# Experts picked by register from weights in SBUF, in place of gathered weights

### What is the reference?

```python
xn = _layernorm(x)
# attention: 16 heads of 16, rotary q and k, causal softmax
q = apply_rope((xn @ Wq + bq).reshape(B, S, H, D), cos, sin)
k = apply_rope((xn @ Wk + bk).reshape(B, S, H, D), cos, sin)
v = (xn @ Wv + bv).reshape(B, S, H, D)
attn = softmax(where(causal, -inf, einsum('bshd,bthd->bhst', q, k) / sqrt(D)))
a = einsum('bhst,bthd->bshd', attn, v).reshape(B, S, E) @ Wo + bo
# experts
scores = sqrt(softplus(xt @ gate_w.T))
_, idx = top_k(scores + gate_b, 2)
cw = per-expert weight of each token, taken from scores at idx
for e in range(8):
    y = y + (cw[:, e, None] * silu(xt @ w1[e].T) * (xt @ w3[e].T)) @ w2[e].T
z = (silu(xt @ sw1.T) * (xt @ sw3.T)) @ sw2.T
out = x + a + (y + z).reshape(Bx, Sx, D)
```

### Which lines change?

The weights of all experts stay in SBUF (`w_13`, and `w_2r`, which is filled by way of HBM), and TensorE's matmuls address the expert of a block by a register. VectorE packs the 23 owners as octal digits into three words; TensorE loads them after the attention and takes each digit out by shift and mask. The gathers of weights, and the writes of `rows` that they read, are gone. The clearing of `xs` is issued by SyncE in four pieces, at units 5 to 8, in place of one transfer by ScalarE's queue; GpSimd waits for all four before its first scatter. It issues two scatters a unit in place of three transfers. The tiles of loaded rows (`xs_s`) lie in `work` instead of over `w_13`. `ORDER` is the same on both sides: one shared pair comes first. Cut to its core:

```diff
-            sp.dma_start(w_13s[:, :, :, :], w13[:, :, :, EXPERTS * INTER:]).then_inc(shared_in, 16)
...
+            sp.wait_ge(vg_ready, BATCH)
+            sp.wait_ge(zero_set, 1)
             for u in range(ROWS_FIRST, UNITS_A):
                 top_away(u)
+                if u < ROWS_FIRST + 4:
+                    lo = (u - ROWS_FIRST) * 6
+                    nb = min(6, BLOCKS - lo)
+                    sp.dma_start(xs[lo * P:(lo + nb) * P, :].rearrange("(n p) d -> p n d", p=P),
+                                 zero[:, :].unsqueeze(1).to_broadcast([P, nb, DIM])).then_inc(xs_zero, 16)
+                if u == ROWS_FIRST + 5:
+                    sp.dma_start(flat_2[:, :].rearrange("(j p) d -> p j d", p=P), w2).then_inc(flat_out, 16)
+                if u == ROWS_FIRST + 8:
+                    sp.wait_ge(flat_out, 16)
+                    sp.dma_start(w_2r, flat_2[0:FLAT, :].rearrange("(e k i) d -> i (e k) d", e=CWC, k=2)).then_inc(shared_in, 16)
...
             sp.wait_ge(scattered, 16 * 2 * TILES)
-            sp.wait_ge(squares_done, 2 * CWC)
+            for e in range(2):
+                sp.wait_ge(turned_out[e], 16 * BATCH)
...
-            moves = iter([(scatter, n) for n in range(2 * TILES)] + [(weights, n) for n in range(BLOCKS)])
+            sent = 0
...
-                    pool.wait_ge(xs_zero, 16)
+                    pool.wait_ge(xs_zero, 16 * 4)
                 if u > RANK_AT:
-                    for _ in range(3):
-                        move, n = next(moves)
-                        move(n)
-            for move, n in moves:
-                move(n)
+                    for n in range(sent, min(sent + 2, 2 * TILES)):
+                        scatter(n)
+                    sent += 2
...
-            act.dma_start(xs[:, :].rearrange("(n p) d -> p n d", p=P),
-                          zero[:, :].unsqueeze(1).to_broadcast([P, BLOCKS, DIM])).then_inc(xs_zero, 16)
...
-                if u >= 1:
-                    by_expert(u - 1)
...
-                dve.tensor_scalar(rows_at[:, :], owners[:, 1, :], float(P), row_ids[:, :], ALU.mult, ALU.add).then_inc(owners_done, 1)
+                step(dve.tensor_tensor(digits[:, :, :], owners[:, 1, :].rearrange("p (g i) -> p g i", i=DIGITS), powers[:, :, :], ALU.mult))
+                step(dve.tensor_reduce(ends_of[:, 0, 0:3], digits[:, :, :], AX.X, ALU.add))
+                dve.tensor_copy(packed[:, :], ends_of[:, 0, 0:3]).then_inc(owners_done, 1)
...
-                    pe.wait_ge(weights_in[n], 16 * blocks_of(w))
                 for i in range(blocks_of(w)):
+                    expert = expert_of(2 * n + i) if kind == ROUTED else EXPERTS
...
-                                weight = weights_of(2 * n + i)[:, 0:KT2 * UPC].rearrange("p (m k i) -> p m k i", m=2, k=KT2)[:, :, k, :]
+                                weight = w_13[:, :, k, bass.ds(expert * INTER, INTER)]
...
-                                weight = weights_of(2 * n + i)[0:HR, KT2 * UPC + k * DIM:KT2 * UPC + (k + 1) * DIM]
+                                weight = w_2r[:, bass.ds(expert, 1), k, :].rearrange("p e d -> p (e d)")
...
+            pe.wait_ge(owners_done, 1)
+            owner_words = [pe.value_load(packed[0:1, n:n + 1], min_val=0, max_val=EXPERTS ** DIGITS - 1) for n in range(3)]
+
+            def expert_of(b):
+
+                return pe.snap((owner_words[b // DIGITS] >> (3 * (b % DIGITS))) & (EXPERTS - 1), min_val=0, max_val=EXPERTS - 1)
+
```

More of the change, by code:

```diff
@@ L21 @@
 SLOTS = BLOCKS * P
-ROW = KT2 * UPC + 2 * DIM
+DIGITS = 8
+NUMBERS = 3 * DIGITS
 FLAT = (EXPERTS + 1) * INTER
@@ L84, in moe_attention_block @@
         w_13 = sb("w_13", [P, 2, KT2, FLAT], BF16)
-        w_13s = sb("w_13s", [P, 2, KT2, INTER], BF16)
-        w_2s = sb("w_2s", [HR, 2, DIM], BF16)
         b_v = sb("b_v", [P, DIM])[:, :]
@@ L102, in moe_attention_block @@
         lower = sb("lower", [P, EXPERTS, EXPERTS])
-        numbers = sb("numbers", [P, BLOCKS])
-        row_ids = sb("row_ids", [P, 1])
+        numbers = sb("numbers", [P, NUMBERS])
+        powers = sb("powers", [P, 3, DIGITS])
+        digits = sb("digits", [P, 3, DIGITS])
+        packed = sb("packed", [P, 3], I32)
         sq_out = sb("sq_out", [P, KT2, INTER], BF16)
@@ L122, in moe_attention_block @@
         ends_of = sb("ends_of", [P, EXPERTS, EXPERTS])
-        owners = sb("owners", [P, 3, BLOCKS])
-        owned = sb("owned", [P, 2, BLOCKS, EXPERTS])
-        rows_at = sb("rows_at", [P, BLOCKS], I32)
+        owners = sb("owners", [P, 2, NUMBERS])
+        owned = sb("owned", [P, 2, NUMBERS, EXPERTS])
         lengths = sb("lengths", [P, 2, CWC])
@@ L128, in moe_attention_block @@
         bound = sb("bound", [P, 4, CWC])
-        block_scale = sb("block_scale", [P, BLOCKS])
+        block_scale = sb("block_scale", [P, NUMBERS])
         weighed = sb("weighed", [P, 2 * TILES, EXPERTS])
@@ L154, in moe_attention_block @@
         ys = nc.dram_tensor("ys", (SLOTS, DIM), F32)
-        rows = nc.dram_tensor("rows", (EXPERTS * P, ROW), BF16)
         flat_2 = nc.dram_tensor("flat_2", (JT * P, DIM), BF16)
[L158 to L171, removed]
+        xs_s = work[:, 0:XS * 2 * DIM].rearrange("p (r n d) -> p r n d", r=XS, n=2)
+        w_2r = work[0:HR, WORK // 2:WORK // 2 + CWC * DIM].bitcast(BF16).rearrange("p (e k d) -> p e k d", e=CWC, k=2)
         parts_s = sb("parts_s", [P, 2, 2, KT2, 2, P], FP16)
@@ L198, in moe_attention_block @@
         flat_out = sem("flat_out")
-        rows_out = sem("rows_out")
         numbers_set = sem("numbers_set")
@@ L211, in moe_attention_block @@
         scattered = sem("scattered")
-        weights_in = [sem(f"weights_in{n}") for n in range(PAIRS)]
         xs_in = [sem(f"xs_in{n}") for n in range(XS)]
@@ L485, in scatter @@
                                         xn[:, t, :], None).then_inc(scattered, 16)
[L487 to L500, removed]
             def gather(n):
@@ L510, in _ @@
                                pattern=[[1, P]], channel_multiplier=-1).then_inc(tri_set, 1)
-            pool.iota(numbers[:, :], pattern=[[1, BLOCKS]], base=0, channel_multiplier=0,
+            pool.iota(numbers[:, :], pattern=[[1, NUMBERS]], base=0, channel_multiplier=0,
                       allow_small_or_imprecise_dtypes=True).then_inc(numbers_set, 1)
-            pool.iota(row_ids[:, :], pattern=[[0, 1]], base=0, channel_multiplier=1,
-                      allow_small_or_imprecise_dtypes=True).then_inc(numbers_set, 1)
+            for i in range(DIGITS):
+                pool.memset(powers[:, :, i:i + 1], float(EXPERTS ** i)).then_inc(numbers_set, 1)
             step(pool.memset(lower[:, :, :], 1.0))
@@ L533, in _ @@
                     pool.wait_ge(norm_done, TILES)
-                    pool.wait_ge(xs_zero, 16)
+                    pool.wait_ge(xs_zero, 16 * 4)
                 if u > RANK_AT:
-                    for _ in range(3):
-                        move, n = next(moves)
-                        move(n)
-            for move, n in moves:
-                move(n)
+                    for n in range(sent, min(sent + 2, 2 * TILES)):
+                        scatter(n)
+                    sent += 2
+            assert sent >= 2 * TILES
             for n in range(YS):
@@ L621, in o_out @@
                 act.activation(o_c[:, u % BACK, :].rearrange("p (s t) -> p s t", s=2), src, ACT.Copy).then_inc(o_out_done, 1)
-            act.wait_ge(zero_set, 1)
-            act.dma_start(xs[:, :].rearrange("(n p) d -> p n d", p=P),
-                          zero[:, :].unsqueeze(1).to_broadcast([P, BLOCKS, DIM])).then_inc(xs_zero, 16)
             act.wait_ge(experts_in, 16)
[L628 to L647, removed]
             def square(n):
@@ L720, in y_out @@
                                ACT.Copy).then_inc(ys_read, 1)
-            act.wait_ge(shared_in, 16 * 2)
+            act.wait_ge(shared_in, 16)
             act.wait_ge(scales_set, 2)
-            act.activation(w_2s[:, :, :], w_2s[:, :, :], ACT.Copy, scale=bound[0:HR, 3, EXPERTS:CWC]).then_inc(w2_scaled, 1)
+            act.activation(w_2r[:, EXPERTS], w_2r[:, EXPERTS], ACT.Copy, scale=bound[0:HR, 3, EXPERTS:CWC]).then_inc(w2_scaled, 1)
             o_out(UNITS_A - 2, ps[:, 6, 0:SEQ].rearrange("p (s t) -> p s t", s=2))
-            tanh(0)
+            if ORDER[0][0] == SHARED:
+                tanh(0)
             o_out(UNITS_A - 1, ps[:, 5, 0:SEQ].rearrange("p (s t) -> p s t", s=2))
+            x_high(0)
+            if ORDER[0][0] == ROUTED:
+                tanh(0)
             x_high(1)
@@ L890, in starts_of @@
                 step(dve.tensor_copy(blocks, nblocks[:, 1, :]))
-                dve.wait_ge(numbers_set, 3)
+                dve.wait_ge(numbers_set, 2 + DIGITS)
                 step(dve.tensor_tensor(ends_of[:, :, :], lower[:, :, :], blocks.unsqueeze(1).to_broadcast([P, EXPERTS, EXPERTS]), ALU.mult))
@@ L896, in owners_of @@
             def owners_of():
-                wide = [P, BLOCKS, EXPERTS]
+                wide = [P, NUMBERS, EXPERTS]
```

(25 more changed lines are left out.)

### What does the profiler show before the change?

The page is one execution under the profiler, slowest core; times in us unless marked ns, Lnnn a source line. Parts: engine busy times, 40 slices in busy tenths (PEclk is TensorE's granted clock), DMA queues, the critical chain, the costliest instruction groups (busy, mean ns, idle before and its releaser), DMA issues.

```text
span 201.1 us, 4290 instructions
## 1 busy us (share of the span) xinstructions
PE 164.2 (82%) x1585; PEld 118.2 (59%) x1585; DVE 128.0 (64%) x330; ACT 90.4 (45%) x184; POOL 105.1 (52%) x156
## 2 busy tenths in 40 slices
PE   7889998999399897899887799489999998994000
PEld 2468886555166565666555577268888886683000
DVE  2879888697346787977541532467888885746351
ACT  6692220332137765867544334243776765510000
POOL 6344733950624322588888888877710000077770
PEclk9999999999759999999999556999999999999555
DMA  4981496694939933234222279789996233225552
GB/s 118 383 326 39 127 171 127 148 172 143 348 124 251 172 73 76 78 90 142 96 90 87 79 210 330 217 281 337 304 372 205 96 108 104 78 81 156 154 160 78
DMA packets 29161, 33.83 MB, mean 168 GB/s; under 512 B 8165, under 2 KB 25749, under 8 KB 29013
## 3 DMA queue, kind: packets, MB, share of 16 engines
q1 hardware_dynamic: 14048, 15.59, 27.5%
q0 software_dynamic: 3376, 11.36, 17.4%
q10 hardware_dynamic: 11717, 6.61, 12.0%
HBM read 21.82 MB, written 14.61 MB: 181 GB/s over the span
## 4 chain that ended last, share of the span: by engine, by line
PE 45%; POOL 26%; issue 9%; DMA 9%; DVE 6%; ACT 2%; POOLq 1%; SPq 1%; ACTq 0%
POOL xs L484 7%; PE ps L1269 7%; PE ps L1102 7%; POOL p_t L505 7%; PE ps L1148 7%; POOL p_t L448 5%; DMA qk<-top_c 5%; PE ps L1309 5%; POOL work L499 4%; PE ps L1112 4%; PE ps L1283 3%; PE ps L1135 2%; PE ps L1247 2%; PE ps L1176 2%; PE ps L1220 2%
## 5 line engine op out<-in xcount | busy, mean ns | idle before, releaser
L613 ACT ACTIVATE p_t<-ps 128x768 f32<-128x768 f32 x32 | 25.8, 807 | 34.6 <-PE ps L1158 34.6
L1158 PE MATMUL ps<-qk 32*128 32x256 f32 (+1 forms) x256 | 33.9, 388 | 0.0
L448 POOL TENSOR_SCALAR_AFFINE_SELECT p_t<-p_t 128x512 f32<-128x512 f32 x32 | 20.1, 644 | 24.5 <-ACT p_t L613 24.3
L505 POOL DMA_INDIRECT p_t<-ys,dest x16 | 15.1, 947 | 33.7 <-DMA ys<-p_t 29.1
L1148 PE MATMUL ps<-qk 32*128 32x128 f32 (+1 forms) x256 | 31.0, 362 | 0.0
L1158 PEld LDWEIGHTS ps<-qk 32*128 32x128 f32 x256 | 24.8, 209 | 3.7 <-issue 2.1
L808 DVE TENSOR_REDUCE top<-ps 128x2 f32<-128x256 f32 x32 | 13.5, 423 | 19.7 <-PE ps L1148 19.4
L1148 PEld LDWEIGHTS ps<-qk 32*128 32x128 f32 x256 | 17.5, 193 | 7.5 <-issue 7.5
L809 DVE TENSOR_REDUCE top<-ps 128x2 f32<-128x512 f32 x32 | 21.8, 680 | 0.0
L1220 PE MATMUL ps<-p_t,v_pad 128*32 128x128 f32 x384 | 15.5, 300 | 6.4 <-POOL p_t L448 6.4
L484 POOL DMA_INDIRECT xs<-xn,dest x16 | 15.7, 982 | 4.1 <-issue 4.1
(11 more groups left out here) (166 smaller groups left out, 339.8 us busy)
## 6 DMA issues: line engine op xcount, KB each, us to landing
xs<-zero ACTq DMA_DIRECT2D x1, 2944.0 KB, 10.2
w<-xs SPq DMA_DIRECT2D x11, 256.0 KB, 5.3
ys<-p_t SPq DMA_DIRECT2D x11, 256.0 KB, 2.1
scratch<-work SPq DMA_DIRECT2D x8, 256.0 KB, 4.9
qk<-scratch SPq DMA_DIRECT2D x16, 128.0 KB, 4.5
w<-in_w SPq DMA_DIRECT2D x1, 1584.0 KB, 9.3
rows<-in_w ACTq DMA_DIRECT2D x4, 352.0 KB
out<-xin SPq DMA_DIRECT2D x4, 256.0 KB, 2.3
```

What stands on the lines that cost most here:

```text
L448: pool.affine_select(out=w, in_=w, compare_op=ALU.is_ge, fill=0.0, base=0, pattern=[[0, 4], [1, P]], channel_multiplier=-1).then_inc(sel_d ...
L505: pool.indirect_dma_start(back[pick][:, t, :], None, ys[:, :], bass.IndirectOffsetOnAxis(ap=dest[:, pick * TILES + t:pick * TILES + t + 1] ...
L613: act.activation(p_t[:, u % RING, i:i + 2, 0:SPARE], ps[:, 4 + i:6 + i, 0:SPARE], ACT.Exp, scale=HD ** -0.5).then_inc(exp_done, 1)
L1158: mm = pe.matmul(ps[:, 4 + i, s * SEQ:s * SEQ + (2 - s) * P], qk[r, b, 1, g, s * P:(s + 1) * P], qk[r, b, 0, g, s * P:], start=(s == 0), s ...
```

### How fast was the old version?

| | before |
|---|---|
| time, median of 3 | 203.53 us |
| profiled execution: time / span | 202.99 / 201.1 us |
| granted TensorE clock, mean | 0.911 |
| busy: TensorE, VectorE, ScalarE, GpSimd | 164.2, 128.0, 90.4, 105.1 us |
| DMA, mean of the span | 168 GB/s, 33.83 MB |
| indirect transfers (q0) | 3376 packets, 11.36 MB |
| chain that ended last | TensorE 45%, GpSimd 26%, issue 9%, DMA 9%, VectorE 6% |

### Did it help?

Change in run time: -5.5%.

The changed kernel takes 192.17 us, median of four runs (190.45 to 192.59), beside 202.91 us for the kernel before (201.79 to 204.49): ratio 0.945, 95% interval 0.936 to 0.954. The profiled executions have spans of 190.3 and 201.1 us.

The account below looks back on a forecast made before the run. Bounds: GpSimd paces the attention from 88.81 to 128 us; TensorE is back to back from 139 us. Sum: 203.5 - 9 (GpSimd) - 5 (clearing) + 4 (input shortage) + 2 (registers) = 195.5 us, range 188 to 206.

Parts of the forecast that it names:

- The removal of the gathers gives nothing under the experts: From 139 us TensorE is back to back at 2.95 us a routed pair, so removing the weight gathers gives nothing.
- 9 us from GpSimd's shorter unit: Attention from 88.81 to 128 us: GpSimd needs 3.64 us a unit, TensorE 3.76; eight units take about 30 us for 39.
- 5 us from the clearing: Attention: moving the 2,944 KB clearing into pieces, with the writes of the weight rows gone, takes 5 us off.
- 4 us lost for want of input at the start of the experts: Last scatter ends one unit before the attention; landing and a load (median 5.3 us) leave TensorE about 4 us short.
- 2 us for register arithmetic: Ahead of TensorE's expert matmuls: 0.1 to 0.3 us a pair, 2 us over twelve; if over 1 us, about 207 us.

### Why the direction and the size came out right, and which terms did not

The prediction was 195.5 us (188 to 206), faster; measured were 192.17 us for 202.91. The main cause of the 10.7 us is two delays of the attention that the change takes away, and neither is in the matmuls of the experts. One came from the single transfer that clears `xs`, the HBM buffer of sorted rows: with it alone replaced by four later pieces, the kernel before took 196.28 us for 202.07 (5.8 us less). The other came from GpSimd, which issued three indirect transfers in each later unit of the attention (one of its 16 rounds) between the selections that TensorE waits for: with this pace put back into the changed kernel, as gathers of 8 KB, it took 196.18 us for 192.17 (4.0 us more; 4.7 beside the changed kernel's second measurement, 191.46). Together they make 9.8 to 10.5 of the 10.7 us, and the rest is within the spread of the runs. The shares depend on the order: with only the single clearing put back into the changed kernel it took 195.41 us, so the clearing is worth 3.2 us there, and GpSimd's relief 6.7 us beside the single clearing.

Term by term:

- **The removal of the gathers gives nothing under the experts: right.** A routed pair, two blocks of 128 rows with their experts' weights, took 2.94 us before and after. Kernels with weight gathers of 304 KB and with gathers of 8 KB took 196.28 and 196.18 us.
- **9 us from GpSimd's shorter unit: the mechanism right, the size too large at the end.** The unit was foretold as 3.64 us and took 3.66, for 4.92 before. From the moment the scatters' destinations are known to the last selection 7.7 us were won, not 9, since in the last units GpSimd waited for TensorE, which ran at the lower clock. At the end of the kernel this pace is worth 4.0 to 4.7 us. The step that failed was to count TensorE's unit at full clock, 3.76 us, for all eight units. The kernel before had half clock from 110.7 to 124.3 us too; there the chain ran through GpSimd alone until 128 us, so the half clock didn't show. With the load of the down weights moved out of the way (below) the stretch was 9.8 us shorter.
- **5 us from the clearing: too small where it acts.** 7.0 us were won before the destinations, of them 6.7 by the clearing alone; of the kernel's time it was worth 5.8 us in the kernel before and 3.2 beside a relieved GpSimd. The prediction placed the clearing in GpSimd's stretch from 88.81 us on; it was issued at 47.29 us. What it did was a wait of TensorE of 3.5 us on a 2 KB row transfer, and then half clock from 52.6 to 59.5 us. The writes of the weight rows, which the prediction had put beside it, count for almost nothing: with the single clearing put back into the kernel without them, the 3.5 us wait came back in full. The row transfer on SyncE's queue took 5.49 us while the 2,944 KB clearing ran on ScalarE's, and one on TensorE's path in the kernel with four pieces took 3.41 us. The Trainium skill, "DMA: Bandwidth & Descriptors", section "Queues, rings and completion order", says that each DMA engine goes round the queues that have work, a packet at a time. The trace agrees in kind: the small transfer went on beside the large one, and took longer.
- **4 us lost for want of input at the start of the experts: the step that failed as a cause.** The changed kernel doesn't wait for input there. It gives back 4.0 us, but because TensorE is late: the load of the down weights, issued at 93.43 us, went ahead of a row transfer on SyncE's queue, which took 6.19 us to land; TensorE idled 2.3 us until 102.27, and from 103 to 117 us its granted clock was 0.53 in the mean, the lower level, 1.2 GHz, for most of it, at which eight score matmuls took 1.58 us for 0.85. With that load moved behind the last row transfer the wait was gone, the clock was 0.98 in the mean until 116 us and the last values matmuls, which end the attention, came 6.0 us earlier. Only then did the foretold wait appear: the last scatter landed 2.40 us after it was issued, its rows took 2.64 us more to load, and TensorE idled 1.5 us for them and soon ran at a clock of 0.56 for 7 us. The kernel took 190.41 us, and its span was 1.7 us shorter. So the shortage was real but hidden behind another delay, and with its low clock it took back most of the 6.0 us. That the term's size came near the 4.0 us lost is luck.
- **2 us for register arithmetic: wrong, none can be measured.** With the experts written into the program the kernel took 191.97 us beside 191.46 for the changed one, and a pair took 2.94 us in both. That the sequencer's slack under the matmuls hides this work is likely, but was not shown apart from that.

The sum ended 3.3 us above the measured time: 2 us for the register term that wasn't there, 0.7 us because 5 + 9 - 4 = 10 us stood for 10.7, and 0.6 us because the kernel before was itself measured that much lower in the runs beside the changed one. That 10 came near 10.7 is luck in part, with errors of both signs: 7.0 for 5, 7.7 for 9, and 4.0 lost for 4 by another mechanism.

### What carries over to other kernels?

Price an indirect transfer by the time that it holds GpSimd (0.94 us at 8 KB as at 304 KB here), not by its bytes, and look at which other work of GpSimd it delays each round. A bulk transfer that nobody waits for can still cost time through a 2 KB transfer that somebody does wait for: here four pieces, issued between the small transfers of later units, took the delay away. Whether the later place or the cutting did it was not tried. When a pacing engine is relieved, look at what that brings forward in the last rounds: here a weight load, and then the last scatter, were next in line, and the half clock that followed made each wait dearer than its length.

### What did the runs show of the hardware?

- An indirect gather held GpSimd for 0.94 us at 8 KB and for 0.95 us at 304 KB (128 rows each), with 0.30 us from one to the next.
- Matmuls whose operand is addressed by a register went out without a gap: eight of 352 columns in 1.19 us, the same as with fixed addresses, though the program has register instructions ahead of them.
- The granted clock fell after short idle stretches that followed a long busy one. In the changed kernel TensorE was busy throughout 84 to 100 us at full clock, waited 2.3 us until 102.27, and ran at half from 103.7 to 117.4 us. In the kernel with the late load it waited 1.5 us twice, from 112.8 and from 115.0 us, and ran at half from 115.4 to 122.2 us. Not every idle stretch did this: the kernel before idled 0.95 us until 98.87 and kept full clock until 110.7. The Trainium skill, "TensorE: Matmul & The Clock Gate", section "What's actually happening", says that the throttled state is the default and that activity releases it. The traces agree, in that the lower level followed idle stretches, and that full clock came back after a stretch of steady work, even though that work ran at half speed.
